# V transposed in two halves, K reloaded piece by piece, the output weight cast into SBUF, and feed-forward casts moved to other places in GpSimd's queue

## The reference

```python
def layernorm(x): return (x - mean(x)) / sqrt(var(x) + 1e-5)

h = layernorm(x)
q, k, v = split3(h @ Wqkv + bqkv)             # 4096 -> 3 x 1024
a = softmax(q @ k.T / 32) @ v                 # one head of width 1024
x = x + layernorm(a @ Wo + bo)                # 1024 -> 4096
t = layernorm(x)[:, perm]                     # 16 groups of 256 channels
t = gelu(t @ up[g]) @ down[g]                 # 256 -> 1024 -> 256 for each group
x = x + layernorm(t[:, unperm])
```

## Time and profile before

| what | value |
|---|---|
| time, median of 3 runs (range) | 1801.64 us (1782.62 to 1875.67) |
| the profiled execution: time; span of its slowest core, 7 | 1765.11 us; 1763.5 us |
| spans of the cores of that execution | 1686.9 to 1763.5 us |
| busy: TensorE, VectorE, ScalarE, GpSimd | 88%, 48%, 36%, 11% |
| DMA, software queue: bytes, share of 16 engines | 174.08 MB, 54.5% |
| DMA, hardware queue: bytes, share of 16 engines | 96.54 MB, 26.1% |
| TensorE waiting for `pb`, core 2; core 6 | 59.9 us; 32.8 us |
| TensorE waiting for the query tile, core 2; core 6 | 40.2 us; 33.3 us |
| TensorE waiting for job results `qev`, core 2; core 6 | 22.0 us; 17.2 us |
| TensorE busy from 700 to 786 us, 945 to 1040 us, 1130 to 1180 us (core 7) | 54.58, 59.70, 20.57 us |

```diff
@@ -35,7 +35,7 @@
 NI = len(ITEMS)
 
 A_ORDER = [("S5", "S1", "S2", "S7", "S6"), ("S5", "S1", "S2", "S7", "S6"),
-           ("S5", "S7", "S1", "S2", "S6"), ("S2", "S5", "S1", "S7", "S6")]
+           ("S5", "S1", "S2", "S7", "S6"), ("S2", "S5", "S1", "S7", "S6")]
 
 TPO = list(range(12)) + [14, 15, 12, 13]
 
@@ -100,7 +100,7 @@
     k_hh = nc.dram_tensor("k_scr", [2, 128, 8, 512], BF16, kind="Internal").ap()
     vt_hh = nc.dram_tensor("vt_scr", [8, 128, S], BF16, kind="Internal").ap()
     h_hh = nc.dram_tensor("h_scr", [2, 128, C], BF16, kind="Internal").ap()
-    wo_hh = nc.dram_tensor("wo_scr", [8, 128, C], BF16, kind="Internal").ap()
+    v_hh = nc.dram_tensor("v_scr", [128, 8, D], BF16, kind="Internal").ap()
     x1_hh = nc.dram_tensor("x1_scr", [T, 128, C], BF16, kind="Internal").ap()
     xc_hh = nc.dram_tensor("xc_scr", [3, 128, C], BF16, kind="Internal").ap()
     ud_hh = nc.dram_tensor("ud_scr", [G, 128, 4096], BF16, kind="Internal").ap()
...
@@ -152,12 +153,12 @@
         return fa[u][("A22", "S5", "S1", "S2", "A11", "S7", "S6")[m]]
 
     kT = [sb(f"kT{i}", [128, 2, S], BF16, slot(KT_AT[i])) for i in range(4)]
-    v_sb = sb("v_sb", [128, T, D], BF16, slot(V_AT))
+    v_sb = [sb("v_lo", [128, 8, D], BF16, slot(V_AT)), sb("v_hi", [128, 8, D], BF16, XB)]
     wo_sb = [sb(f"wo_sb{i}", [128, 8, 512], BF16, slot(WO_AT[i])) for i in range(8)]
     attnT = sb("attnT", [128, T, 512], BF16, slot(AT_AT))
-    oT = sb("oT", [128, 8, 512], BF16, XB)
-    probs = sb("probs", [128, S], BF16, XB + 8 * KB)
-    bo_sb = [sb("bo_lo", [128, 2048], BF16, XB + 12 * KB),
+    oT = sb("oT", [128, 8, 512], BF16, slot(O_AT))
+    probs = sb("probs", [128, S], BF16, slot(O_AT + 1))
+    bo_sb = [sb("bo_lo", [128, 2048], BF16, slot(O_AT + 1) + 4 * KB),
              sb("bo_hi", [128, 2048], BF16, M + 256)]
     pb = [sb(f"pb{i}", [128, C], BF16, R + i * 8 * KB) for i in range(2)]
     u = [sb(f"u{i}", [128, C], BF16, R + (16 + 8 * i) * KB) for i in range(2)]
...
@@ -428,24 +431,23 @@
                         else:
                             g.wait_ge(s_hs[t % 2].h, 16)
                         load_x8(t)
-                    elif s in (7, 8, 20):
-                        for _i in range(2):
+                    elif s >= 7:
+                        for _i in range(2 if s < 10 else 1):
                             cast_ud(nud)
                             nud += 1
-                    elif 9 <= s <= 16:
-                        g.dma_start(out=wo_hh[s - 9], in_=wo_h[s - 9]).then_inc(s_woc.h, 16)
-                    elif 17 <= s <= 19:
-                        t = s - 4
-                        g.dma_start(out=xc_hh[t - 13], in_=x_h[t * 128:(t + 1) * 128, :]
-                                    ).then_inc(s_xc.h, 16)
-
-                g.wait_ge(s_pm.h, 7 * NJ)
-                for t in range(2):
-                    g.dma_start(out=u[t][:], in_=x_h[t * 128:(t + 1) * 128, :]).then_inc(s_u[t].h, 16)
+
+                g.wait_ge(s_pm.h, made(42, M2))
+                for cq, m in enumerate((M4, M4, M4, M4, M5, M3, M7, M6)):
+                    if cq >= 3:
+                        g.wait_ge(s_pm.h, made(43, m))
+                    g.dma_start(out=wo_sb[cq][:],
+                                in_=wo_h[cq].rearrange("p (d m) -> p d m", d=8)).then_inc(s_wo.h, 16)
                 g.dma_start(out=bo_sb[0][:], in_=bo_h[:, 0:2048]).then_inc(s_bo.h, 16)
                 for i in range(4):
                     g.wait_ge(s_st[i].h, 16 * stores_before(NJ + i // 2))
                 g.dma_start(out=bo_sb[1][:], in_=bo_h[:, 2048:]).then_inc(s_bo.h, 16)
+                for t in range(2):
+                    g.dma_start(out=u[t][:], in_=x_h[t * 128:(t + 1) * 128, :]).then_inc(s_u[t].h, 16)
 
                 def pow_x(t):
                     g.wait_ge(s_v3.h, t + 1)
@@ -471,13 +473,16 @@
                             src = x_h[(t + 1) * 128:(t + 2) * 128, :]
                         g.dma_start(out=u[(t + 1) % 2][:], in_=src
                                     ).then_inc(s_u[(t + 1) % 2].h, 16)
+                    for _i in range(2):
+                        if 1 <= t and nud < 32:
+                            cast_ud(nud)
+                            nud += 1
+                    if 9 <= t < 12:
+                        g.dma_start(out=xc_hh[t - 9], in_=x_h[(t + 4) * 128:(t + 5) * 128, :]
+                                    ).then_inc(s_xc.h, 16)
                     if t >= 1:
                         pow_x(t - 1)
                     store_x1(t)
-                    if t < 13:
-                        for _i in range(2):
-                            cast_ud(nud)
-                            nud += 1
                 assert nud == 32
                 pow_x(T - 1)
 
@@ -527,7 +532,7 @@
                     un = unit_of(j)
                     kind, i = pair_of(j)
                     for k in range(2):
-                        sy.wait_ge(s_ja.h, 3 * j + 2 + k)
+                        sy.wait_ge(s_ja.h, 3 * j + 3 - k)
                         sy.wait_ge(s_jd.h, 5 * j + 4 + k)
                         f = 2 * i + k
                         if kind == "q":
@@ -543,9 +548,10 @@
                     sy.wait_ge(s_h1.h, 32 + t - 8 + 1)
                     sy.dma_start(out=h_hh[t - 12], in_=xb[t % 2][:]).then_inc(s_hs[t - 12].h, 16)
 
-                def load_wo(cq):
-                    sy.dma_start(out=wo_sb[cq][:], in_=wo_hh[cq].rearrange("p (d m) -> p d m", d=8)
-                                 ).then_inc(s_wo.h, 16)
+                def v_transpose(f, half):
+                    sy.dma_start_transpose(v_sb[1][:, :, f * 128:(f + 1) * 128],
+                                           vt_hh[f][:, half * 1024:(half + 1) * 1024]
+                                           ).then_inc(s_vl.h, 16)
 
                 for j in range(NJ):
                     store_job(j)
@@ -561,11 +567,16 @@
                         for i in range(4):
                             sy.wait_ge(s_st[i].h, 16 * stores_before(18 + i // 2))
                         sy.wait_ge(s_pm.h, made(19, M6))
-                        for i in range(4):
-                            for un in range(2):
-                                sy.dma_start(out=kT[i][:, :, un * 512:(un + 1) * 512],
-                                             in_=k_hh[un, :, 2 * i:2 * i + 2, :]
-                                             ).then_inc(s_kl.h, 16)
+                        sy.wait_ge(s_tp.h, 4 * 14)
+                    if 21 <= j < 29:
+                        i, un = divmod(j - 21, 2)
+                        sy.dma_start(out=kT[i][:, :, un * 512:(un + 1) * 512],
+                                     in_=k_hh[un, :, 2 * i:2 * i + 2, :]).then_inc(s_kl.h, 16)
+                    if 22 <= j < 30:
+                        v_transpose(j - 22, 0)
+                    if j == 31:
+                        sy.wait_ge(s_vl.h, 16 * 8)
+                        sy.dma_start(out=v_hh[:], in_=v_sb[1][:]).then_inc(s_vs.h, 16)
                     if j == 41:
 
                         for i in range(4):
@@ -574,17 +585,14 @@
                         for tt in range(4):
                             sy.dma_start(out=qT[tt][:], in_=q_hh[0, :, :, tt * 128:(tt + 1) * 128]
                                          ).then_inc(s_q[tt].h, 16)
+                        sy.wait_ge(s_vs.h, 16)
+                        for f in range(4):
+                            v_transpose(f, 1)
                     if j == 42:
                         sy.wait_ge(s_pm.h, made(42, M6))
-                        for f in range(8):
-                            sy.dma_start_transpose(v_sb[:, :, f * 128:(f + 1) * 128],
-                                                   vt_hh[f]).then_inc(s_vl.h, 16)
-                        sy.wait_ge(s_woc.h, 16 * 8)
-                        for cq in range(3):
-                            load_wo(cq)
-                sy.wait_ge(s_pm.h, 7 * NJ)
-                for cq in range(3, 8):
-                    load_wo(cq)
+                        sy.dma_start(out=v_sb[0][:], in_=v_hh[:]).then_inc(s_vlo.h, 16)
+                        for f in range(4, 8):
+                            v_transpose(f, 1)
                 for i in range(4):
                     sy.wait_ge(s_st[i].h, 16 * stores_before(NJ + i // 2))
 
...
@@ -750,7 +758,7 @@
                     elif m == M7:
                         tn.wait_ge(s_jd.h, 5 * j + 2)
                     elif m == M6:
-                        tn.wait_ge(s_ja.h, 3 * j + 3)
+                        tn.wait_ge(s_ja.h, 3 * j + 2)
 
                     if j % 2 == 0:
                         tn.wait_ge(s_bf.h, 5 * s + {M4: 2, M5: 1, M1: 3, M2: 2, M3: 5, M7: 1, M6: 4}[m])
...
@@ -889,7 +897,8 @@
                         scores(4 * cn, 0, (0, 1, 2, 3))
                     if cn == 1:
                         tn.wait_ge(s_Te.h, 8)
-                        tn.wait_ge(s_vl.h, 128)
+                        tn.wait_ge(s_vl.h, 16 * 16)
+                        tn.wait_ge(s_vlo.h, 16)
```

(42 more changed lines are left out.)

### The profile page before, as it was taken

How to read it: one execution, slowest core, us unless ns; L and a number is a source line. 1 busy time by engine, 2 the same in 40 slices (tenths; PEclk the granted TensorE clock), 3 DMA queues, 4 the chain that set the end, 5 groups by cost and what they waited for, 6 DMA issues and landing times.

```text
span 1763.5 us, 32099 instructions; the slowest of 8 cores (1686.9 to 1763.5 us)
## 1 busy us (share of the span) xinstructions
PE 1545.5 (88%) x12160; PEld 1178.5 (67%) x12160; DVE 855.1 (48%) x1424; ACT 639.9 (36%) x803; POOL 202.2 (11%) x368
## 2 busy tenths in 40 slices
PE   3899999989699998939999659939399999999995
PEld 3789998868588887514444324414178888888884
DVE  6666666565233442301625413714264666556555
ACT  4231221131001110202434222513176777767765
POOL 4101011100011110000101000101000121111210
PEclk8899999999899999969999879969699999999998
DMA  9985999999698998971669994985997776686745
GB/s 144 159 142 95 142 145 183 154 163 157 103 136 129 143 147 135 177 216 31 109 124 123 128 102 80 121 126 99 264 351 189 180 203 179 192 205 162 209 135 202
DMA packets 191333, 272.66 MB, mean 155 GB/s; under 512 B 133744, under 2 KB 147056, under 8 KB 179568
## 3 DMA queue, kind: packets, MB, share of 16 engines
q0 software_dynamic: 41584, 174.08, 54.5%
q1 hardware_dynamic: 149600, 96.54, 26.1%
HBM read 290.50 MB, written 91.23 MB: 216 GB/s over the span
## 4 chain that ended last, share of the span: by engine, by line
PE 73%; DMA 15%; DVE 4%; SPq 3%; issue 3%; ACT 1%; POOL 0%; DVEq 0%; POOLq 0%; ACTq 0%
PE bank L765 25%; PE ps_f L934 13%; PE ps_m L920 13%; PE ps_p L865 7%; PE ps_p L852 6%; DMA u<-x 5%; PE ps_s L822 4%; PE ps_g L723 3%; DMA q_scr<-qev 3%; DMA vt_scr<-qev 3%; SPq L580 2%; DMA x_scr<-u 1%; PE ps_t L709 1%; DMA qT<-q_scr 1%; DVE bnst L1163 1%
## 5 line engine op out<-in xcount | busy, mean ns | idle before, releaser
L765 PE MATMUL bank<-A,fb 128*128 128x256 bf16 x2816 | 323.6, 276 | 26.2 <-ACT qev L991 23.4
L765 PEld LDWEIGHTS bank<-A,fb 128*128 128x128 bf16 x2816 | 277.4, 99 | 63.0 <-issue 28.4
L865 PE MATMUL ps_p<-wo_sb,oT 128*128 128x512 bf16 x1024 | 229.6, 386 | 94.5 <-DVE pb L1396 94.5
L1117 ACT ACTIVATE midT<-ps_m 128x1024 bf16<-128x1024 f32 x256 | 248.1, 1020 | 117.0 <-PE ps_m L920 116.8
L865 PEld LDWEIGHTS ps_p<-wo_sb,oT 128*128 128x128 bf16 x1024 | 101.2, 99 | 220.4 <-issue 103.7
L920 PE MATMUL ps_m<-h2T,ud_sb 128*128 128x256 bf16 x2048 | 244.5, 273 | 0.5 <-ACT midT L1117 0.5
L934 PE MATMUL ps_f<-ud_sb,midT 128*128 128x256 bf16 x2048 | 244.3, 273 | 0.0
L765 PE MATMUL bank<-S,fb 128*128 128x256 bf16 x2112 | 240.0, 273 | 1.4 <-ACT sd L976 1.4
L765 PEld LDWEIGHTS bank<-S,fb 128*128 128x128 bf16 x2112 | 206.0, 98 | 25.4 <-issue 2.0
L920 PEld LDWEIGHTS ps_m<-h2T,ud_sb 128*128 128x128 bf16 x2048 | 200.1, 98 | 24.4 <-issue 0.8
L934 PEld LDWEIGHTS ps_f<-ud_sb,midT 128*128 128x128 bf16 x2048 | 200.3, 98 | 23.2
(11 more groups left out here) (97 smaller groups left out, 1333.7 us busy)
## 6 DMA issues: line engine op xcount, KB each, us to landing
out<-ob POOLq DMA_DIRECT2D x56, 512.0 KB, 3.9
fb<-wk POOLq DMA_DIRECT2D x32, 512.0 KB, 11.8
fb<-wv POOLq DMA_DIRECT2D x32, 512.0 KB, 9.7
x_scr<-u POOLq DMA_DIRECT2D x16, 1024.0 KB, 10.5
xf<-x_scr SPq DMA_DIRECT2D x16, 1024.0 KB, 7.2
ud_sb<-ud_scr SPq DMA_DIRECT2D x16, 1024.0 KB, 12.9
xq<-x_scr POOLq DMA_DIRECT2D x56, 256.0 KB, 5.5
u<-x POOLq DMA_DIRECT2D x13, 1024.0 KB, 13.5
```

Of the source, the lines that this page charges most:

```text
L765: i = tn.matmul(to, b_form(s, m)[:, ct, :], a_form(un, m)[:, ct, :], start=(fresh and ct == 0), stop=(ct == 15), skip_group_check=not fresh)
L865: i = tn.matmul(bank_ps(r)[:], oT[:, dt, (t % 4) * 128:(t % 4 + 1) * 128], wo_sb[cq][:, dt, :], start=(dt == 0), stop=(dt == 7))
L1117: s.activation(midT[gg % 2][:, 4 * h:4 * h + 4, :], ps_m[h][:], AF.Gelu).then_inc(s_gel.h, 1)
```

## The result

The changed kernel takes 1690.05 us (median of 4 runs, 1685.36 to 1698.47); the kernel before, run beside it, takes 1792.13 us. Some executions of any kernel are slow ones, over 1.5% above its fastest or with one half of the cores over 1% behind the other at a lower clock; the ratios, and the times of the experiments, leave these out. The ratio is 0.954, 95% interval 0.942 to 0.966: faster, by about 82 us. Its profiled execution took 1693.66 us; the spans of its cores are 1656.9 to 1692.1 us, 1670.9 us on average, against 1686.9 to 1763.5 us and 1716.3 us before. So the mean core gained 45 us and the slowest one 71 us.

What follows compares the result with a forecast made beforehand. TensorE was taken to set the end, pausing only for transfers in three places. Savings of 84 + 25 + 15 less 15 gave 109 us, raised to 116: 1801.64 - 116, about 1686 us, 8 times in 10 between 1645 and 1735.

Steps and rivals of the forecast that it cites:

- Main cause: Output projection: loads of x no longer wait behind two feed-forward casts in GpSimd's queue; `pb` waits of 94.5 us fall, 84 saved.
- The term for core 7: Output projection of the profiled core: of 94.5 us in four waits for `pb`, about 10 us left, 84 saved.
- The late end of the casts: Output projection: ending the casts at the ninth tile removes the last `pb` wait, which reaches through the feed-forward weights' load.
- Failed step: the query tile: Wait for the fifth query tile, 31.4 us: earlier, smaller transposes of V and output-weight loads leaving the queue save about 25 us.
- the output weight's cast: Eight pieces behind the last two jobs, 13.5 to 19.1 us each, window about 95 us; overlapping, charged 15 us, bias included.
- Failed step: the jobs: Waits for weight jobs' results: spreading K's reload, with lighter casts beside the second weight pass, saves about 15 of 23.4 us.
- The sum: Whole kernel: 84 + 25 + 15 - 15 = 109 us; a little more, 116, taken off the measured median of 1801.64 us.
- the slowest core loses most to late loads of x: Across cores: those that lost less before gain less, and the slowest counts, so a little more than 109 us is gained.
- The prediction's way to a slower kernel: Output-weight casts and V's transposes choke shared transfer engines: first projection waits over 100 us, about 1840 us; slower by over 2%: 0.03.

## Why the prediction was right, and where it was not

Forecast were 1686 us, 1645 to 1735, and faster at 0.90; measured were 1690.05 us.

**Main cause, right.** The gain was to come from loads of x that no longer wait behind two feed-forward casts in GpSimd's queue. It did: TensorE's waits for `pb` fell from 48.9 to 6.4 us on the mean core and from 94.5 to 6.3 us on core 7, where the longest transfer into or out of a tile of x went from 47.2 to 21.5 us. With place and number of the casts put back the kernel took 1766.48 us instead of 1690.05. The term for core 7 was 84 us saved; it saved 88.2 us.

**Place or number.** The prediction named the place, the smaller number and the early end together. The place was the one that moved the time of the slowest core: put back alone, 1747.63 us. The load of tile t+1 can start only when tile t-1 is stored, which leaves it less than two tiles of time; casts ahead of it in the queue take that away, and behind it they don't. With only the number put back (and the casts of the last tiles of x) the kernel took 1691.04 us. The late end of the casts did cost a single wait of about 30 us through the feed-forward weights, as the prediction had it, but casts issued earlier delayed the jobs by 16.9 us (last product at 707.8 instead of 690.9 us), so for the slowest core the exchange was even; the mean core gained 9.8 us by it.

| time; mean span of the cores; mean wait for `pb`, all in us | casts behind the load of x | casts ahead of it |
|---|---|---|
| few and early, as changed | 1690.05; 1670.9; 6.4 | 1747.63; 1706.1; 30.6 |
| many and late, as before | 1691.04; 1680.7; 29.9 | 1766.48; 1708.5; 48.4 |

**Failed step: the query tile, forecast to save 25 us.** It saved nothing (35.7 us before, 38.4 us after, mean core). The prediction counted transposes of V as work that leaves or shrinks, and charged the output weight's cast only with its own landing, 15 us ahead of the first projection. It did not ask what those casts do to SyncE's queue. Four half transposes took 82.8 us of that queue on the slowest core while the casts ran, 12.15 us after them, and 7.69 us on another core when the casts were held back; over the eight cores it is 51 to 83 us against 6.6 to 8.8. With no such casts the wait was 0.7 us and the time 1661.61 us. TensorE never waited for the output weight, though each piece took 42.9 us to land (median on the slowest core) where the prediction had reckoned with 13.5 to 19.1; the window for them was also longer than its 95 us (before, on core 7, 105.8 us from the last product of the jobs alone to the first of the projection). The 15 us, and more, were paid as the wait for the query tile. A way to keep the casts and lose that wait on every core was not found: with the casts held back until the transposes had landed, five cores still waited 31.5 to 35.6 us.

Two windows of 20 us of the changed kernel on its slowest core, core 1, show how (DMA by queue: packets, MB, share of 16 engines), from 720 us with the casts in flight, from 780 us without:

```profile
q0 software_dynamic: 386, 2.83, 69.1%
q1 hardware_dynamic: 371, 0.09, 4.5%
```

```profile
q1 hardware_dynamic: 7168, 4.22, 93.9%
q0 software_dynamic: 20, 0.06, 1.5%
```

With both queues busy the packets come about one for one, 371 to 386, but a cast's packet carries 2.83 MB / 386 = 7.3 KB and one of the transposes 0.09 MB / 371 = 0.24 KB, so the transposes get 3% of the bytes. On core 0 the same 20 us have 566 and 565. The Trainium skill, page "DMA: Bandwidth & Descriptors", section "Queues, rings and completion order", states that each DMA engine goes round its queues packet by packet; the one-for-one count agrees with it.

**Failed step: the jobs, forecast to save 15 us, by K's spread reload and lighter casts.** The waits of the jobs on their results (20.8 us on the mean core) went, but waits for sums of products and for reloaded tokens came in their place (21.5 us), and the last product began only 3.6 us earlier. Feed-forward casts among the jobs were not lighter in effect: they delayed the loads of the weights (43.1 us of waits for K's weights on core 1, 8.3 us with 6 early casts), and took back 16.9 us of the 711.4 - 690.9 = 20.5 us that the rest of the change had won there. Which part of the rest won them, K's reload, the output weight's casts that left this stage or the reordered copies, no run separates.

**The sum.** On core 7, from which the terms were read, 109 us were to be saved and 104.2 were, but not where they were expected: its projection became 94.5 us shorter and began 9.8 us earlier, where the query tile, the jobs and the output weight were to bring 25 + 15 - 15 = 25 us. On the mean core these brought 0.2 us.

That the forecast lay only 4 us off is in part luck. It took its sum off the median of the timed runs, 1801.64 us; the two executions on which the ratio rests took 1762.35 and 1782.62 us. So the base was about 29 us too high, and the 116 us taken off it were about 34 more than the 82 gained. Off the span of the profiled core, 1763.5 us, the 109 us would have given 1654.5, 38 us under the slowest core after.

It also supposed that the slowest core loses most to late loads of x, and the runs bear that out: the three slowest cores before (1763.5, 1746.6 and 1741.8 us) had the longest waits for `pb` (94.5, 70.3 and 59.9 us), and the cores' spans lay 77 us apart before, 89 us with the casts' place put back and 35 us after. The time follows the slowest core, so removing an uneven wait brought more than its mean of 42.5 us.

The prediction's way to a slower kernel, at about 1840 us, was that the output weight's casts and the transposes of V choke the shared DMA engines, with over 100 us of waiting before the projection and late loads of x. It did occur in kind, but cost 38.4 us of waiting on the mean core, and the loads of x were no longer late.

## What to carry to other kernels

In a queue that issues both urgent loads and work for later, put the later work behind the urgent load, at a point where the load's buffer is already free; its place was worth 58 us here, while moving part of it to another stage gained the slowest core nothing and the mean core 9.8 us. Before a large cast is moved into a stage, look at what small-packet traffic another queue has in that stage: here the two queues shared the DMA engines about packet for packet, and the one with packets of 0.24 KB got 3% of the bytes. Take the slowest core's waits and their spread over the cores, not only the mean: a wait that differs from core to core can cost more than its mean, here 71 us on the slowest core of the profiled executions against 45 us on the mean one.

## What was not expected of the hardware

A DMA transpose occupies SyncE's own queue while DMA engines are busy with casts. Single transposes of 128 by 1024 took 32.93 and 39.95 us to issue beside the casts of the output weight, 1.5 to 18.1 us among the jobs, and 1.3 to 5.0 us once those casts had landed (changed kernel, core 1), so the store and the loads behind could not even be issued. A plain load suffers too: with the casts held back until the transposes had landed, one load of a query tile took 33.78 us to issue on core 5 while 8 MB of casts were in flight, against a median of 0.53 us.
